# New instruction orders for a fused language-model layer: GpSimd's casting DMAs and subtractions moved, other engines reordered

## The edit

All four compute engines get a new list, and the PSUM banks are assigned anew; the instructions of each stage stay as they are. GpSimd's list now begins with the rsqrt of the first norm ("LN") and issues the first casting load of w13 behind it; loads 1 to 3 come once 6 units are mixed, load 5 once 25 are. More "GO" waits stand in its list. GpSimd takes 16 "LO" (14 before), VectorE 8 (10 before); GpSimd 5 "LO2" and 5 "G3" (6 and 2 before), VectorE 6 and 1 (5 and 4 before). The embedding output ("EM", "HE") is computed earlier, and ScalarE takes the one "DT" that VectorE had. Each order is one line of the file; here they are broken.

```diff
-AV_BANKS = [5, 6, 6, 2, 4]
+AV_BANKS = [7, 5, 7, 0, 4]
...
-PE_ORDER = [('WU', 0), ('ET', 0), ('VT', 0), ('GR', 0), ('GW', (1, 0)), ('YV', 0), ('GW', (0, 0)), ('RV', 0), ('GW', (1, 1)),
-  ('QK', 0), ('GW', (0, 1)), ('S', 0), ('QK', 1), ('S', 1), ('GW', (1, 2)), ('GW', (0, 2)), ('S', 2), ('DT', 0), ('S', 3),
+PE_ORDER = [('WU', 0), ('ET', 0), ('VT', 0), ('GR', 0), ('GW', (1, 0)), ('YV', 0), ('EM', 0), ('GW', (0, 0)), ('RV', 0), ('GW', (1, 1)),
+  ('QK', 0), ('GW', (0, 1)), ('S', 0), ('S', 1), ('QK', 1), ('GW', (1, 2)), ('GW', (0, 2)), ('S', 2), ('QK', 2), ('DT', 0), ('S', 3),
...
-ACT_ORDER = [('ET', 0), ('GR', 0), ('VT', 0), ('LM', 1), ('GE', (1, 0)), ('GE', (0, 0)), ('QE', 0), ('GE', (1, 1)),
+ACT_ORDER = [('ET', 0), ('LM', 1), ('VT', 0), ('GR', 0), ('HE', 0), ('GE', (1, 0)), ('GE', (0, 0)), ('GE', (1, 1)), ('QE', 0),
...
-  ('MS', 3), ('MIX', 15), ('L3', 0), ('LO', (1, 0)), ('LO', (1, 1)), ('LO', (1, 2)), ('LO', (2, 1)), ('LO', (2, 2)), ('MS', 4),
-  ('LO', (2, 3)), ('LI', 0), ('AT', 3), ('LO', (3, 0)), ('LO', (3, 1)), ('AT', 4), ('LO', (4, 0)), ('G2', (0, 0)), ('L1', 1),
+  ('MS', 3), ('MIX', 15), ('L2', 0), ('M0', 4), ('L3', 0), ('AT', 3), ('LO', (2, 2)), ('MS', 4), ('LO', (3, 0)), ('LO', (3, 1)),
+  ('LO', (3, 2)), ('LO', (3, 3)), ('LO', (4, 0)), ('LI', 0), ('AT', 4), ('L1', 1), ('G2', (0, 0)), ('L2', 1), ('L3', 1),
...
-POOL_ORDER = [('HI', 0), ('LN', 0), ('HI', 1), ('HI', 2), ('LO', (0, 0)), ('HI', 3), ('LO', (0, 1)), ('GO', 14),
-  ('LO', (0, 2)), ('MS', 0), ('HI', 4), ('LO', (0, 3)), ('HI', 5), ('LO', (1, 3)), ('MS', 1), ('GO', 24),
-  ('LO', (2, 0)), ('MS', 2), ('HI2', 0), ('LO', (3, 2)), ('LO', (3, 3)), ('LO', (4, 2)), ('L1', 0), ('MS', 3), ('MS', 4),
-  ('HI2', 1), ('LO', (4, 3)), ('LO', (5, 0)), ('LO', (5, 1)), ('LO', (5, 2)), ('HI2', 2), ('LO', (5, 3)), ('HI2', 3),
-  ('L1', 1), ('LO2', 0), ('LO2', 1), ('LO2', 2), ('I1', 0), ('LO2', 3), ('LO2', 4), ('G3', (1, 1)), ('G3', (1, 2)),
-  ('I1', 1), ('LO2', 10)]
+POOL_ORDER = [('LN', 0), ('HI', 0), ('GO', 6), ('HI', 1), ('HI', 2), ('HI', 3), ('GO', 10), ('LO', (0, 0)), ('LO', (0, 2)),
+  ('LO', (0, 3)), ('HI', 4), ('MS', 0), ('GO', 17), ('LO', (1, 0)), ('GO', 20), ('LO', (1, 1)), ('MS', 1), ('LO', (1, 2)),
+  ('GO', 25), ('HI', 5), ('LO', (1, 3)), ('GO', 27), ('LO', (2, 0)), ('MS', 2), ('LO', (2, 1)), ('MS', 3), ('LO', (2, 3)),
+  ('HI2', 0), ('MS', 4), ('HI2', 1), ('L1', 0), ('LO', (4, 1)), ('LO', (4, 2)), ('LO', (4, 3)), ('LO', (5, 0)), ('LO', (5, 1)),
+  ('LO', (5, 3)), ('L1', 1), ('HI2', 2), ('G3', (0, 0)), ('HI2', 3), ('G3', (0, 1)), ('G3', (0, 2)), ('I1', 0), ('LO2', 3),
+  ('LO2', 4), ('G3', (1, 0)), ('G3', (1, 1)), ('LO2', 7), ('I1', 1), ('LO2', 8), ('LO2', 10)]
...
-QK_BANKS = [(7, 6), (5, 7), (4, 5), (7, 5)]
+QK_BANKS = [(4, 5), (6, 4), (7, 6), (5, 7)]
```

More of the change, by code:

```diff
@@ L54 @@
 FLOOR = 1e-5 * float(np.sqrt(EPS))
-PE_ORDER = [('WU', 0), ('ET', 0), ('VT', 0), ('GR', 0), ('GW', (1, 0)), ('YV', 0), ('GW', (0, 0)), ('RV', 0), ('GW', (1, 1)), ('QK', 0), ('GW', (0, 1)), ('S', 0), ('QK', 1), ('S', 1), ('GW', (1, 2)), ('GW', (0, 2)), ('S', 2), ('DT', 0), ('S', 3), ('QK', 2), ('GW', (2, 0)), ('S', 4), ('DT', 1), ('QK', 3), ('S', 5), ('DT', 2), ('GW', (2, 1)), ('S', 6), ('DT', 3), ('V', 0), ('S', 7), ('DT', 4), ('V', 1), ('S', 8), ('AV', 0), ('AV', 1), ('DT', 5), ('S', 9), ('DT', 6), ('SQ', 0), ('AV', 2), ('S', 10), ('DT', 7), ('RB', 0), ('S', 11), ('DT', 8), ('AV', 3), ('WO', (0, 0)), ('S', 12), ('SQ', 1), ('DT', 9), ('WO', (0, 1)), ('S', 13), ('DT', 10), ('RB', 1), ('S', 14), ('DT', 11), ('AV', 4), ('AV', 5), ('EM', 0), ('SQ', 2), ('S', 15), ('DT', 12), ('WO', (0, 2)), ('WO', (0, 3)), ('DT', 13), ('RB', 2), ('EM', 1), ('DT', 14), ('AV', 6), ('WO', (1, 0)), ('SQ', 3), ('WO', (1, 1)), ('DT', 15), ('QT', 0), ('RB', 3), ('AV', 7), ('U3', (0, 0, 0)), ('SQ', 4), ('U1', (0, 0, 0)), ('U1', (0, 0, 1)), ('RB', 4), ('U3', (0, 0, 1)), ('WO', (1, 2)), ('WO', (1, 3)), ('U1', (0, 1, 0)), ('U1', (0, 1, 1)), ('U3', (0, 1, 0)), ('U3', (0, 1, 1)), ('U3', (0, 2, 0)), ('U1', (0, 2, 0)), ('QT', 1), ('U1', (0, 2, 1)), ('U3', (0, 2, 1)), ('U1', (1, 0, 0)), ('U1', (1, 0, 1)), ('U3', (1, 0, 0)), ('U1', (1, 1, 0)), ('U3', (1, 0, 1)), ('U3', (1, 1, 0)), ('U1', (1, 1, 1)), ('U1', (1, 2, 0)), ('U3', (1, 1, 1)), ('IT', (0, 0)), ('U1', (1, 2, 1)), ('U3', (1, 2, 0)), ('U3', (1, 2, 1)), ('IT', (0, 1)), ('DN', (0, 0)), ('IT', (0, 2)), ('DN', (0, 1)), ('DN', (0, 2)), ('DN', (0, 3)), ('DN', (0, 4)), ('IT', (1, 0)), ('IT', (1, 1)), ('IT', (1, 2)), ('DN', (1, 0)), ('DN', (1, 1)), ('DN', (1, 2)), ('DN', (1, 3)), ('DN', (1, 4))]
@@ L58 @@
-ACT_ORDER = [('ET', 0), ('GR', 0), ('VT', 0), ('LM', 1), ('GE', (1, 0)), ('GE', (0, 0)), ('QE', 0), ('GE', (1, 1)), ('GE', (0, 1)), ('QE', 1), ('EXP', 0), ('EXP', 1), ('EXP', 2), ('EXP', 3), ('GE', (1, 2)), ('GE', (0, 2)), ('DT', 0), ('EXP', 4), ('EXP', 5), ('QE', 2), ('EXP', 6), ('EXP', 7), ('GE', (2, 0)), ('DT', 1), ('EXP', 8), ('EXP', 9), ('DT', 2), ('QE', 3), ('EXP', 10), ('GE', (2, 1)), ('EXP', 11), ('DT', 3), ('EXP', 12), ('EXP', 13), ('EXP', 14), ('EXP', 15), ('DT', 4), ('US', 0), ('DT', 5), ('EXP', 16), ('EXP', 17), ('DT', 6), ('EXP', 18), ('EXP', 19), ('DT', 7), ('RB', 0), ('EXP', 20), ('EXP', 21), ('US', 1), ('EXP', 22), ('EXP', 23), ('DT', 9), ('EXP', 24), ('EXP', 25), ('DT', 10), ('RB', 1), ('EXP', 26), ('DT', 11), ('EXP', 27), ('US', 2), ('EXP', 28), ('HE', 0), ('EXP', 29), ('DT', 12), ('EXP', 30), ('EXP', 31), ('DT', 13), ('RB', 2), ('L1', 0), ('HE', 1), ('US', 3), ('DT', 14), ('L3', 0), ('DT', 15), ('QT', 0), ('US', 4), ('RB', 3), ('RB', 4), ('G1', (0, 0)), ('G3', (0, 0)), ('G1', (0, 1)), ('G3', (0, 1)), ('QT', 1), ('G1', (0, 2)), ('G3', (0, 2)), ('G1', (1, 0)), ('IM', (0, 0)), ('IM', (0, 1)), ('G1', (1, 1)), ('G3', (1, 0)), ('IM', (0, 2)), ('IT', (0, 0)), ('G1', (1, 2)), ('G3', (1, 1)), ('G3', (1, 2)), ('IT', (0, 1)), ('IT', (0, 2)), ('IM', (1, 1)), ('IM', (1, 2)), ('IT', (1, 0)), ('IT', (1, 1)), ('IT', (1, 2))]
@@ L59 @@
-DVE_ORDER = [('EC', 0), ('LM', 0), ('LM', 1), ('LN', 0), ('VS', 0), ('QE', 0), ('MAX', 0), ('MAX', 1), ('QE', 1), ('RT', 0), ('MIX', 0), ('RT', 1), ('MIX', 1), ('MAX', 2), ('QE', 2), ('MAX', 3), ('RT', 2), ('MIX', 2), ('MAX', 4), ('RT', 3), ('QE', 3), ('MIX', 3), ('MAX', 5), ('RT', 4), ('MIX', 4), ('MAX', 6), ('M0', 0), ('VE', 0), ('RT', 5), ('MAX', 7), ('VE', 1), ('MIX', 5), ('MAX', 8), ('RT', 6), ('M0', 1), ('RT', 7), ('MIX', 6), ('MAX', 9), ('MS', 0), ('MIX', 7), ('RT', 8), ('MIX', 8), ('MAX', 10), ('AT', 0), ('RT', 9), ('MAX', 11), ('DT', 8), ('MIX', 9), ('MAX', 12), ('MS', 1), ('RT', 10), ('RT', 11), ('MIX', 10), ('M0', 2), ('MAX', 13), ('MIX', 11), ('AT', 1), ('MAX', 14), ('RT', 12), ('MIX', 12), ('RT', 13), ('M0', 3), ('MIX', 13), ('MS', 2), ('MAX', 15), ('RT', 14), ('MIX', 14), ('L1', 0), ('AT', 2), ('RT', 15), ('L2', 0), ('M0', 4), ('MS', 3), ('MIX', 15), ('L3', 0), ('LO', (1, 0)), ('LO', (1, 1)), ('LO', (1, 2)), ('LO', (2, 1)), ('LO', (2, 2)), ('MS', 4), ('LO', (2, 3)), ('LI', 0), ('AT', 3), ('LO', (3, 0)), ('LO', (3, 1)), ('AT', 4), ('LO', (4, 0)), ('G2', (0, 0)), ('L1', 1), ('LO', (4, 1)), ('L2', 1), ('L3', 1), ('G2', (0, 1)), ('G3', (0, 0)), ('LI', 1), ('GA', (0, 0)), ('G3', (0, 1)), ('G2', (0, 2)), ('GA', (0, 1)), ('I0', 0), ('G3', (0, 2)), ('GA', (0, 2)), ('IA', 0), ('I1', 0), ('LO2', 5), ('IB', 0), ('LO2', 6), ('G2', (1, 0)), ('I2', (0, 0)), ('I2', (0, 1)), ('LO2', 7), ('G2', (1, 1)), ('G3', (1, 0)), ('LO2', 8), ('I2', (0, 2)), ('G2', (1, 2)), ('LO2', 9), ('GA', (1, 0)), ('I0', 1), ('GA', (1, 1)), ('I1', 1), ('GA', (1, 2)), ('IA', 1), ('IB', 1), ('I2', (1, 0)), ('I2', (1, 1)), ('I2', (1, 2)), ('Y', 0), ('Y', 1)]
@@ L60 @@
-POOL_ORDER = [('HI', 0), ('LN', 0), ('HI', 1), ('HI', 2), ('LO', (0, 0)), ('HI', 3), ('LO', (0, 1)), ('GO', 14), ('LO', (0, 2)), ('MS', 0), ('HI', 4), ('LO', (0, 3)), ('HI', 5), ('LO', (1, 3)), ('MS', 1), ('GO', 24), ('LO', (2, 0)), ('MS', 2), ('HI2', 0), ('LO', (3, 2)), ('LO', (3, 3)), ('LO', (4, 2)), ('L1', 0), ('MS', 3), ('MS', 4), ('HI2', 1), ('LO', (4, 3)), ('LO', (5, 0)), ('LO', (5, 1)), ('LO', (5, 2)), ('HI2', 2), ('LO', (5, 3)), ('HI2', 3), ('L1', 1), ('LO2', 0), ('LO2', 1), ('LO2', 2), ('I1', 0), ('LO2', 3), ('LO2', 4), ('G3', (1, 1)), ('G3', (1, 2)), ('I1', 1), ('LO2', 10)]
```

(4 more changed lines are left out.)

## What the kernel has to compute

```python
# tokens x: (8, 256); D = 512, H = 16 heads, head half-width 16, F = 1408
h = (emb[x] @ W + b) * sqrt(512)                       # vecs (75 wide) -> 512
z = layernorm(h)
q, k = z @ Wq.T, z @ Wk.T ; v = z @ Wv.T               # each head has two q and two k of 16
p1, p2 = softmax(q1 @ k1.T / 4), softmax(q2 @ k2.T / 4)
attn = p1 @ v - lambda_full * (p2 @ v)
attn = attn * rsqrt(mean(attn**2) + 1e-5) * subln_weight * (1 - LAMBDA_INIT)
h = h + attn @ Wo.T
xq = quant_input(layernorm(h))                          # rounded to 127 steps of the row's maximum
x1, x3 = split(xq @ w13.T)                              # 1408 columns each
gated = square(relu(x1)) * x3
inner = rmsnorm(gated) * norm_w
h = h + quant_input(inner) @ w2.T
```

## The kernel as it stood

| | |
|---|---|
| median of 3 runs | 130.83 us (130.08 to 132.61) |
| profiled execution | 130.62 us, span of its slowest core (core 1) 128.8 us |
| spans of the 8 cores | 122.5 to 128.8 us, granted TensorE clock 0.946 to 0.986 |
| TensorE / VectorE / ScalarE / GpSimd busy | 109.5 / 93.6 / 68.6 / 49.2 us |
| GpSimd's issues of the casting loads of w13 | at 7.27, 13.27 (two), 41.6, 55.1 and 57.2 us |
| GpSimd's issues of the casting loads of w2 | at 70.9, 86.9, 91.6 and 93.7 us |
| GpSimd w_lo, 128x512 and 128x384 (L286), mean | 1183 ns, 14 of them |
| VectorE w_lo (L535), mean | 1069 ns, 10 of them |
| VectorE ratio (L463), mean of 16 | 524 ns |

### Its profile

The page is one execution under the profiler, slowest core; times in us unless marked ns, Lnnn a source line. Parts: engine busy times, 40 slices in busy tenths (PEclk is TensorE's granted clock), DMA queues, the critical chain, the costliest instruction groups (busy, mean ns, idle before and its releaser), DMA issues.

```text
span 128.8 us, 2137 instructions; the slowest of 8 cores (122.5 to 128.8 us)
## 1 busy us (share of the span) xinstructions
PE 109.5 (85%) x666; PEld 70.7 (55%) x666; DVE 93.6 (73%) x200; ACT 68.6 (53%) x215; POOL 49.2 (38%) x50
## 2 busy tenths in 40 slices
PE   5969159999999968999999946999934999999990
PEld 3748158454555324545445423675813888886860
DVE  2412102379699999999998996998999989988202
ACT  0313003196899678998999908314050656953400
POOL 2450600000004500893534931349969229085000
PEclk9999965899999999999999996899999999999999
DMA  2789999999999999999999991005377000000202
GB/s 24 126 117 170 219 314 324 289 287 324 271 293 321 323 301 316 316 272 244 293 280 289 306 285 55 0 0 129 115 184 228 0 5 0 0 0 0 81 0 81
DMA packets 15542, 23.13 MB, mean 180 GB/s; under 512 B 1472, under 2 KB 7616, under 8 KB 15532
## 3 DMA queue, kind: packets, MB, share of 16 engines
q1 hardware_dynamic: 10060, 14.25, 38.7%
q0 software_dynamic: 4704, 8.73, 26.8%
q10 hardware_dynamic: 768, 0.03, 0.4%
HBM read 22.48 MB, written 0.52 MB: 179 GB/s over the span
## 4 chain that ended last, share of the span: by engine, by line
PE 30%; DVE 23%; POOL 16%; issue 13%; DMA 11%; ACT 4%; POOLq 0%; DVEq 0%; SPq 0%
PE scores L693 8%; DVE neg_max L457 6%; DMA weights<-wk_t 6%; POOL w_lo L286 5%; DVE probs L469 5%; DVE ratio L463 4%; PE bank L669 4%; POOL w_lo L291 3%; PE bank L733 3%; DMA vecs<-emb,idx 3%; DMA idx<-ids 2%; POOL rms L270 2%; PE bank L701 2%; PE scores L765 2%; PE scores L766 2%
## 5 line engine op out<-in xcount | busy, mean ns | idle before, releaser
L352 ACT ACTIVATE probs<-scores,neg_max 128x256 f32<-128x256 f32 x64 | 29.7, 485 | 2.9 <-DVE neg_max L457 2.7
L286 POOL TENSOR_TENSOR w_lo<-w,w_hi 128x512 fp32r<-128x512 f32 (+1 forms) x14 | 16.4, 1183 | 35.8 <-DMA w<-w_t 25.6
L457 DVE TENSOR_REDUCE neg_max<-scores 128x4 f32<-128x1024 f32 x16 | 19.5, 1217 | 4.8 <-PE scores L693 4.7
L693 PE MATMUL scores<-k_split,q_all 64*128 64x512 f32 x64 | 18.4, 650 | 1.1 <-ACT probs L352 1.1
L469 DVE SCALAR_TENSOR_TENSOR probs<-probs,ratio 128x256 f32<-128x256 f32 x32 | 15.8, 534 | 0.2
L669 PE MATMUL bank<-weights,emb_ct 128*76 128x256 f32 (+1 forms) x56 | 11.5, 356 | 3.5 <-DMA weights<-wk_t 3.5
L749 PE MATMUL scores<-w_lo,q_t 128*128 128x512 f32 (+1 forms) x32 | 12.6, 394 | 2.2 <-DVE w_lo L535 2.2
L701 PEld LDWEIGHTS bank<-ident,probs 128*128 128x128 f32 x64 | 7.0, 143 | 13.1 <-issue 8.4
L352 ACT ACTIVATION_READ_ACCUMULATOR probs<-scores,neg_max 128x1 f32 x64 | 13.9, 217 | 0.0
L701 PE MATMUL bank<-ident,probs 128*128 128x128 f32 x64 | 10.5, 285 | 2.2 <-DVE probs L469 1.8
L750 PE MATMUL scores<-w_hi,q_t 128*128 128x512 f32 (+1 forms) x32 | 12.2, 381 | 0.0
(11 more groups left out here) (152 smaller groups left out, 210.2 us busy)
## 6 DMA issues: line engine op xcount, KB each, us to landing
w_hi<-w_t POOLq DMA_DIRECT2D x4, 1024.0 KB, 12.9
w<-w_t SPq DMA_DIRECT2D x4, 1024.0 KB, 19.3
weights<-w_t SPq DMA_DIRECT2D x3, 768.0 KB, 23.3
w<-w_t SPq DMA_DIRECT2D x2, 768.0 KB, 22.2
w_hi<-w_t POOLq DMA_DIRECT2D x2, 768.0 KB, 16.5
w_hi_a<-w_t POOLq DMA_DIRECT2D x2, 768.0 KB, 6.8
weights<-wv_t SPq DMA_DIRECT2D x2, 512.0 KB, 17.2
wo<-wo_t SPq DMA_DIRECT2D x1, 1024.0 KB, 18.9
```

The source lines that it names most:

```text
L286: pool.tensor_tensor(low, raw, high.bitcast(F32), ALU.subtract).then_inc(lo_ok, 1)
L352: activation(probs[:, n % SLOTS, a, :], b[0][:, a * T:(a + 1) * T], ACT.Exp, bias=neg_max[:, n, a:a + 1], accum_out=sums[:, n, a:a + 1]).t ...
L457: vec.tensor_reduce(neg_max[:, 2 * n:2 * n + 2, :].rearrange("p u a -> p (u a)"), scores[n % 2][:, :].rearrange("p (a t) -> p a t", a=4), ...
L693: last = matmul(b[s][:, :], q_all[rows, c, y, i * P:(i + 1) * P], k_split[rows, c, :, :].rearrange("p a t -> p (a t)"), start=True, stop=True)
```

## Forecast, written ahead of the run

TensorE was taken to bound the kernel through attention, VectorE close behind, and again in the FFN. 130.8 - 3.2 - 2.0 - 2.3 + 0.5 - 0.3 = 123.5 us, stated as 124.0 us for new waits; range 120.5 to 128.5 us.

## On the chip

Run time went down by 5.4%.

The kernel after takes 124.75 us (median of 4 runs, 123.11 to 126.12) against 131.72 us for the kernel before on the same chip: ratio 0.9464, 95% interval 0.9379 to 0.9548, so 5.4% faster. The time lies close to the forecast (124.0 us, range 120.5 to 128.5).

A forecast was written before the change was run, and what follows sets the result against it.

The forecast's parts named there:

- the start: TensorE's wait for wk's second piece and low clock after it: 3.2 us gained from the gap, 2.0 us from the clock.
- Three casting loads share the DMA engines with these small pieces.: At the start: after the change only one does, from about 13 us, so wk's second piece lands around 13.5 to 14.5 us.
- The stall near 71 us: VectorE's ratio held behind GpSimd's DMA issue and three subtractions, feeding TensorE: 2.3 us of TensorE's 3.9 us gained.
- The later stall: One w_lo took 4.67 us, said to arise the same way as the ratio's 4.09 us; not cured, 0.5 us lost.
- The stall not cured: Behind the casting load of w2's second piece: one short rsqrt and six subtractions, a longer chain; 0.5 us lost.
- Earlier embedding products: They fill the start and shorten the end of attention a little: 0.3 us gained.
- 0.5 us held back for a new wait: Orders are new everywhere, so some wait will be new too: 124.0 us said instead of the sum 123.5 us.
- The strongest way to the other side: Later casting loads and long chain hold VectorE 6 to 7 us before the FFN: 131.5 us; slower by over 2%: 0.06.

## Afterwards

### Why the prediction was right, and where its terms were off

The main cause that a single edit isolates is the start. In the kernel before, the first casting load of w13 went out at 7.27 us, ahead of the second piece of wk, and slowed it: the 256 KB took 7.9 us to land, against 3.5 us in the kernel after and 2.9 us where only this load was moved. TensorE stood 3.55 us and then worked for 8.4 us at a granted clock of 0.64. With the two entries "casting load" and "rsqrt of the first norm" exchanged in the kernel before, and nothing else, it took 129.05 us against 132.54, ratio 0.961 (0.9445 to 0.9775), where the whole change has 0.9464 (0.9379 to 0.9548). That was the forecast's first reason, and it held.

The total was partly luck. The whole change also cured older stalls (4.9 us where that was tried alone). If the effects add, its new lists brought about 7 us more, for which the forecast had 0.3, and one new stall took 9.6 us back, for which the forecast had 0.5. These two misses largely cancelled.

Point by point:

- The start, forecast as 3.2 us of gap and 2.0 us of clock. The exchange alone gave 5.2 us by its ratio (132.5 x 0.039), though its interval allows 3.0 to 7.4 us and the medians give 3.5 us. The clock part shows plainly: 0.64 between 17.6 and 26 us before, 1.00 after. How the gain divides into gap and clock was not measured. The Trainium skill's "TensorE: Matmul & The Clock Gate", Part 1, has a clock of 1.2 GHz when idle and 2.4 GHz when busy; the trace agrees, eight products of 128x128 taking 1.96 us at a granted clock of 0.50 (17.6 to 19.6 us, right behind the stop) and 1.04 us at 1.00.
- "Three casting loads share the DMA engines with these small pieces." It is the first one's place that matters. Holding back the second and third as well, to the time when 6 units are mixed, gave a ratio of 0.9588 (0.9433 to 0.9742), not to be told from 0.961. They were issued from 13.27 us on, and where the first is out of the way the piece lands by 13.8 us. In the kernel before, the piece was still under way then (it landed at 17.49 us on core 1), so a share of theirs in that delay is not ruled out.
- The stall near 71 us, a ratio of 0.22 us that took 4.09 us, forecast as 2.3 us gained. It is gone in the kernel after, and the cause holds: with the casting loads moved behind the subtractions that followed them, in the kernel before, the ratio took 1.08 us beside the same chain and the kernel 126.74 us against 132.32, ratio 0.9632 (0.9491 to 0.9774). That edit cured the later stall too, so 4.9 us is the price of both together and not of this one.
- The later stall, a w_lo of 4.67 us, was said to come about "in the same way". Not quite: it began 0.44 us after the issue had ended, when the first of four subtractions was already running, and lasted through those four and the next issue. It too went with the issues moved (0.74 us at most).
- The stall not cured, a casting load of w2 with a short rsqrt and six subtractions behind it, forecast as 0.5 us lost. The place was right and the size was wrong: measured, it is 9.6 us. VectorE's w_lo took 6.67 us for 0.55, TensorE stood 5.4 us for a_t, and its granted clock was 0.57 for the next 4 us, an estimated 1.7 us more (4 x 0.43). Moving this one casting load behind the six subtractions took the kernel after from 124.75 to 115.17 us, ratio to the kernel before 0.8646 (0.8565 to 0.8727) instead of 0.9464. Read as a loss against the kernel before, where the old stall's stretch held waits of 2.2 and 1.7 us, it is at least 1.5 us (5.4 - 2.2 - 1.7), over 3 us with its clock, and still far from 0.5.
- Earlier embedding products, forecast as 0.3 us gained, and 0.5 us held back for a new wait. The new lists gave far more than that, and it covered the mis-sized stall. With the chain cured they are 17.4 us faster than the kernel before (115.17 against 132.54), of which the exchange explains 5.2 and the cured stalls 4.9 us, if they add. The other 7 us are a remainder that was not taken apart; TensorE's waits for rstd (0.9 us), for exponentials (1.1 us) and for xn and ffn_col (1.7 and 1.2 us) are gone or at 0.2 us. Which new places did that is open.
- The strongest way to the other side was that late casting loads and the long chain hold VectorE for 6 to 7 us and give back the early start, for 131.5 us. The hold came as described, 6.67 us, and it cost more than the start had brought. The kernel stayed 5.4% faster only because the new lists and the cured stalls brought more than had been put down for them.

So the total came out by a sum of which the first term was sized about right and two others missed in opposite directions. One result stays untidy: putting the casting loads back to their early places in the kernel after brought TensorE's wait back (3.82 us on core 1) and a median span of 124.1 us over the cores for 120.0, but a ratio of 0.960 (0.9456 to 0.9745), whose interval overlaps that of the kernel after. The start's worth in the new lists lies between 1.8 and 4.1 us.

### What to carry to other kernels

Order the DMA issues of different queues by who waits: a bulk load issued 2.4 us ahead of a small piece on another queue doubled the piece's landing time (7.9 for 3.5 us). Put a GpSimd DMA issue behind a chain of subtractions and not ahead of it: a chain after it can hold one VectorE instruction until the chain ends, and a short rsqrt of 0.6 us between the two did not prevent that. Look then at the chain that follows next, since the moved issue now stands ahead of that one. And price a long stop of TensorE with the low clock that may follow: here 3.55 us and 5.37 us of standing still were each followed by a stretch at about 0.6 of the full clock, which cost an estimated 3.0 us (8.4 x 0.36) and 1.7 us (4 x 0.43) more.

### What the runs showed of the hardware

- A GpSimd DMA issue ahead of a chain of GpSimd's subtractions can make one VectorE instruction last until the chain ends. With an issue ahead: 4.09 us for 0.22 beside three subtractions, 6.67 us for 0.55 beside a short rsqrt and six, 4.67 us for 0.55 beside four and the next issue. With the issue moved behind: 1.08 us beside the same three, at most 1.37 us beside the same six. That it happens only with an issue right ahead is not shown: with the casting loads moved in the kernel before, one xn took 2.78 us for 0.43 beside three subtractions that a rsqrt parted from the last issue.
- The Trainium skill's "SBUF — State Buffer", section "SBUF: two separate sides", says that VectorE and GpSimd share a port pair as an exclusive lock held for a whole instruction, and that GpSimd writes the descriptors of its DMAs through it. The ratio and the w_lo beside a chain without an issue ahead agree, each delayed by less than one of GpSimd's subtractions (mean 1.24 us). With an issue ahead the hold lasted seven instructions, and that xn's lasted two, longer than one instruction's lock explains. Why is open: no run here looked at the descriptors' writes.
- In the fastest kernel, whose TensorE waits at most 2.6 us on any core (for the gather at the start) and 1.1 us later, all eight cores kept a granted clock of 1.00 and spanned 111.6 to 112.9 us. In every other profile the cores' mean clocks ran from 0.941 to 0.986, also where no wait was longer than 2.2 us (the exchange alone, 122.3 to 125.2 us), so the longest wait alone does not tell when the clock falls. A stop cost the metric more than it cost a single core: curing the 5.4 us wait gave 7.3 us on a core's span and 9.6 us in the time of the slowest core.
